# Moving work between engines in a four-stage transformer block: ternary weights on ScalarE, routing weights applied at the end, a half-empty weight chunk in one block

## The chip, the cores and the metric

One core of a Trainium2 chip runs the whole program in one launch. The metric is device time in microseconds (us), from the start of an execution to its end, as the median of a few executions of the same program. The engines are named as in the profile: PE (TensorE, matrix products; PEld is its weight load), DVE (VectorE), ACT (ScalarE), POOL (GpSimd) and SP (SyncE, which here only starts transfers). Each engine runs its own list of instructions in order, and they wait for each other by semaphores.

## The reference

The input is x, 4 sequences of 256 tokens with 256 features. Four stages follow, each on the layer-normed x and each added back with a gate tanh(g):

```python
x = x + tanh(g_xattn[0]) * L0_xattn(layernorm(x), ctx_2048, mask, ...)   # 16 heads, 64 keys, masked
x = x + tanh(g_ffn[0])   * L0_ffn(layernorm(x), w1, b1, ln_g, ln_b, w2, b2)
x = x + tanh(g_xattn[1]) * L1_xattn(layernorm(x), ctx_2048, ...)         # int8 fake-quantised q and output
x = x + tanh(g_ffn[1])   * L1_ffn(layernorm(x), gate_w, expert_gate_up, ...)

# L0_ffn: ternary weights
def weight_quant(w):
    scale = 1.0 / clip(mean(abs(w)), 1e-05)
    return clip(round(w * scale), -1.0, 1.0) / scale
h = gelu(silu(act_quant(rms_norm(x)) @ weight_quant(w1).T + b1))          # 1024 inner
h = layer_norm(h, ln_g, ln_b)
y = act_quant(rms_norm(h)) @ weight_quant(w2).T + b2

# L1_ffn: 16 experts of 176, 4 per token, and one shared expert of 704
probs = softmax(x @ gate_w.T); topk_w, topk_idx = top_k(probs, 4)
topk_w = topk_w / topk_w.sum(-1)
shared = (silu(x @ sg.T) * (x @ su.T)) @ shared_down.T * sigmoid(x @ shared_gate_vec.T)
sparse = sum over experts e of (silu(x @ g[e].T) * (x @ u[e].T)) @ d[e].T * combine[:, e]
y = shared + sparse
```

## The kernel before

The 1024 tokens are eight tiles of 128 (t), two per sequence (b). Everything up to the routing of the last stage is cut into small pieces named by a stage and a sequence, such as `x1:0`. One string, `ORDER`, lists all pieces; each engine walks this same list and issues only its own part of each piece, so the string sets the order on every engine at once.

The first sixty microseconds hold the first attention for sequences 0 and 1. The pieces of it that matter here: `q0` (queries), `max0` (upper bounds of the logits, a DVE reduction L1202), `exp0` (logits on PE, exponentials on ACT L839), `pv0` (weighted values on PE), `o0` (division by the sums, DVE), `go` and `x1` (output projection, gate and residual; DVE L1222 and L1226), `h_stats`/`h_rows` (layer norm). Between them lie preparations: `ternary` (L1156 to L1177, the absolute sums of w1 and w2 on DVE, a tiny product on PE, L1865, that adds them up over partitions, and three passes that scale, clip and round 128x2048 numbers per matrix), `weights1` (the int8 weights of the second attention, DVE L1128 to L1154), and `ehi:e`/`elo:e`, which split expert e's weights into a high half (ACT L864) and a low half (DVE L1353) and store them for later.

The last stage begins with the router. Tokens' logits are made in two groups, tiles 0 to 3 and 4 to 7. `rz` subtracts the maximum and takes the exponentials on ACT; `rt` finds the top four on DVE; `rw` (`route_weights`, POOL) selects the four exponentials, sums them, raises the sum to a power, multiplies by the gate and writes the weight of each expert and each token's number behind the token's row. `sc` and `scatter_rows` (POOL, L745) then write each row four times to `xs` in memory, sorted by expert, 16 indirect transfers per group. The list of POOL is: scatter of group 0, `route_weights(1)`, scatter of group 1.

Meanwhile PE runs the shared expert, whose 704 hidden units lie in six chunks of 128; the last is half empty. Each chunk is run for two halves of the tokens, so n goes from 0 to 11. For each n, `gate_or_up` makes the gate block and the up block (six products of 128x512 each, L1950 to L1952), ACT applies silu (L995), DVE multiplies (L1587), ACT and DVE split the result into halves (L1002, L1595), and `shared_down` (twelve products of 128x256, L1964 to L1966) adds it to the output. Between these DVE does one piece of `tile_tables` per n, which tells for each of the 47 tiles of sorted rows which expert it belongs to.

When all rows are scattered, SP reads them back transposed (L585), two tiles at a time, and the tile phase runs for 47 tiles: `gate_up` (PE L2019 to L2021), silu and split on ACT and DVE, transposes (L2031 to L2033), `tile_down` (L2050 to L2054), a scaling on ACT by the row's weight (L1038), and an indirect write to `ys` on POOL (L782). At the end the four parts of each token are read back and added (`add_parts`, L1665 to L1670, and L1692 to L1696, with one sum on POOL, L787).

## Time and profile before

| | us |
|---|---|
| median of 3 runs | 431.14 |
| lowest and highest run | 429.82, 431.62 |
| the profiled execution, its own time | 429.39 |
| its span, first to last instruction | 427.6 |
| busy: PE, DVE | 323.8, 312.0 |
| busy: ACT, POOL | 214.6, 172.5 |

The span is 1.8 us shorter than the time of the same execution, since something lies around it at start and end. No engine is busy all the time. In the page's 40 slices DVE is near full from about 21 us to 220 us, and PE from 280 us on. So the share of busy time of the whole run says little, and each stage is read by itself.

### The profile page before, as it was taken

To read this page: it belongs to the slowest core of one execution; us is meant where nothing else is said; L and a number is where in the kernel's file an instruction comes from. 1 tells how busy PE (TensorE), PEld (TensorE's weight loads), DVE (VectorE), ACT (ScalarE), POOL (GpSimd) and SP (SyncE) were. 2 spreads that over 40 slices of the span, in tenths; PEclk is the share of its full clock that TensorE was granted. 3 is DMA by queue.
4 is the path that set the end of the run, shared out by engine and by line. 5 is a ranking of instruction groups with operands and counts; after the bars stand their busy time and mean duration, and the time that the engine had idled before them with its cause. 6 is when DMAs were issued, how large, how long until landed. Compare 5 with 4: busy or idle time off the path is not lost.

```text
span 427.6 us, 7183 instructions
## 1 busy us (share of the span) xinstructions
PE 323.8 (76%) x2083; PEld 230.0 (54%) x2088; DVE 312.0 (73%) x820; ACT 214.6 (50%) x411; POOL 172.5 (40%) x270
## 2 busy tenths in 40 slices
PE   0659897677596655687798977999996899999800
PEld 0446695356384323474577855555554667777600
DVE  2689949959887989897957595588778755555555
ACT  1204245489964696754425332554543566666500
POOL 2560518610204342230222047787721456555542
PEclk9988699996588876895968665899999999999975
DMA  6995661387565000560540021355759566677654
GB/s 177 411 375 155 199 213 46 112 271 226 191 212 178 0 2 1 214 269 1 188 105 2 1 97 43 121 156 152 234 149 144 139 142 164 166 163 161 246 184 161
DMA packets 76454, 65.91 MB, mean 154 GB/s; under 512 B 49953, under 2 KB 68513, under 8 KB 75649
## 3 DMA queue, kind: packets, MB, share of 16 engines
q1 hardware_dynamic: 72624, 54.57, 43.3%
q0 software_dynamic: 3792, 10.88, 7.1%
q8 instruction: 19, 0.31, 0.3%
q14 instruction: 19, 0.15, 0.1%
HBM read 33.66 MB, written 27.18 MB: 142 GB/s over the span
## 4 chain that ended last, share of the span: by engine, by line
DVE 27%; PE 19%; issue 18%; POOL 15%; ACT 10%; DMA 7%; SPq 2%; POOLq 0%; ACTq 0%; DVEq 0%
POOL ys L782 6%; POOL xs L745 5%; PE ps L1803 3%; DVE mx L1202 3%; PE ps L1747 3%; DMA early<-xs 2%; DMA ys<-qhl,mid 2%; PE ps L1812 2%; ACT mid L849 2%; DVE bst L1071 2%; DMA early<-proj 1%; SPq L474 1%; ACT early L959 1%; PE ps L1712 1%; DVE early L1277 1%
## 5 line engine op out<-in xcount | busy, mean ns | idle before, releaser
L782 POOL DMA_INDIRECT ys<-qhl,mid x47 | 46.8, 995 | 50.0 <-ACT qhl L1038 35.5
L1653 DVE TENSOR_TENSOR late<-hT,late 128x176 f16<-128x176 f32 x47 | 16.9, 360 | 32.5 <-ACT late L1030 32.5
L745 POOL DMA_INDIRECT xs<-early,mid x32 | 33.8, 1057 | 10.3 <-issue 9.5
L647 POOL TENSOR_SCALAR ve<-mv 128x2 f32<-128x2 f32 x16 | 4.9, 304 | 79.3 <-DVE mv L1074 79.1
L2019 PE MATMUL ps<-early 128*128 x94 | 29.6, 315 | 6.8 <-DVE late L1653 4.2
L1038 ACT ACTIVATE qhl<-ps,wT 128x256 f32<-128x256 f32 x47 | 22.3, 474 | 21.1 <-PE ps L2054 17.0
L2021 PE MATMUL ps<-early 128*128 x94 | 29.4, 312 | 0.0
L2020 PE MATMUL ps<-early 128*128 x94 | 29.3, 312 | 0.0
L1202 DVE TENSOR_REDUCE mx<-ps 128x8 bf16<-128x512 f32 x32 | 20.4, 684 | 5.1 <-PE ps L1763 5.0
L1786 PE MATMUL ps<-qhl,early 128*128 128x256 f16 x64 | 19.6, 306 | 3.2 <-ACT PT L839 3.1
L1030 ACT ACTIVATE late<-hT 128x176 f16<-128x176 f32 x47 | 18.5, 393 | 6.7 <-DVE hT L1629 6.4
L798 ACT ACTIVATE hT<-ps 128x256 f32<-128x256 f32 x24 | 8.4, 380 | 23.0 <-PE ps L1712 22.8
L1950 PE MATMUL ps<-xhl,late 128*128 128x512 f16 x48 | 18.7, 390 | 1.4 <-issue 0.8
L1002 ACT ACTIVATE qhl<-oo 128x512 f16<-128x512 f32 x12 | 7.6, 630 | 23.9 <-DVE oo L1587 23.9
L1023 ACT ACTIVATE hT<-ps 128x176 f32<-128x176 f32 x47 | 14.8, 315 | 9.0 <-PE ps L2021 6.9
L1787 PE MATMUL ps<-qhl,early 128*128 128x256 f16 x64 | 19.3, 302 | 0.0
L1788 PE MATMUL ps<-qhl,early 128*128 128x256 f16 x64 | 19.3, 302 | 0.0
L1789 PE MATMUL ps<-mT,negs 128*128 128x256 bf16 x64 | 19.2, 299 | 0.0
L1951 PE MATMUL ps<-xhl,late 128*128 128x512 f16 x48 | 18.7, 389 | 0.0
L1952 PE MATMUL ps<-xhl,late 128*128 128x512 f16 x48 | 18.7, 389 | 0.0
L1803 PE MATMUL ps<-V,PT 128*128 128x34 f32 x128 | 17.8, 305 | 1.0 <-DVE X L1311 1.0
L1747 PE MATMUL ps<-hT,wT 128*128 128x256 f32 x32 | 14.5, 632 | 5.2 <-ACT hT L798 4.7
(313 smaller groups left out, 1072.5 us busy)
## 6 DMA issues: line engine op xcount, KB each, us to landing
early<-wx SPq DMA_DIRECT2D x10, 608.0 KB, 5.8
xs<-xhl SPq DMA_DIRECT2D x5, 1152.0 KB, 5.3
wx<-late SPq DMA_DIRECT2D x5, 608.0 KB, 3.3
wx<-xhl SPq DMA_DIRECT2D x5, 608.0 KB, 3.3
late<-experts SPq DMA_DIRECT2D x6, 384.0 KB, 4.8
early<-w SPq DMA_DIRECT2D x2, 1024.0 KB, 11.4
PT<-ys SPq DMA_DIRECT2D x2, 1024.0 KB, 8.4
early<-ys SPq DMA_DIRECT2D x4, 512.0 KB, 5.0
```

What stands on the lines that cost most here:

```text
L745: gp.indirect_dma_start(xs, bass.IndirectOffsetOnAxis(idx[:, t, k:k + 1], 0), XRi[:, t, :], None, bounds_check=XROWS - 1).then_inc(scat_do ...
L782: gp.indirect_dma_start(ys, bass.IndirectOffsetOnAxis(tok[:, i:i + 1], 0), oev[:, i % NOUT, :], None, bounds_check=TOP * B * S + NT * P - ...
L1038: nc.scalar.activation(oev[:, i % 4, :], ps[:, 6 + i % 2, 0:D], ACT.Copy, scale=cwt[:, i:i + 1]).then_inc(out_evac, 1)
L1202: v.tensor_reduce(mx[:, u, :].rearrange("p (i c k) -> p c i k", i=4, k=2)[:, c], ps[:, c, :].rearrange("p (i k m) -> p i k m", i=4, k=2), ...
L1747: ins = mm(ps[:, bank, c * S:(c + 1) * S], w[:, k, c * P:(c + 1) * P], hT[:, k, b * S:(b + 1) * S], start=k == 0, stop=k == KC - 1)
L1786: mm(o, high, qh[:, b % 2, c, :], start=True, stop=False)
L1787: mm(o, high, ql[:, b % 2, c, :], start=False, stop=False)
L1788: mm(o, low, qh[:, b % 2, c, :], start=False, stop=False)
L1803: ins = mm(ps[:, bank, VW * j:VW * (j + 1)], PT[:, b % 2, i, c, u * P:(u + 1) * P], V[layer][:, b, j, :], start=True, stop=True)
L2019: mm(o, x(0, k), w(0, k), start=k == 0, stop=False)
L2020: mm(o, x(1, k), w(0, k), start=False, stop=False)
L2021: ins = mm(o, x(0, k), w(1, k), start=False, stop=k == KC - 1)
```

## The change

There are four edits, and `ORDER` is rewritten around them.

1. The ternary weights. ACT now makes the absolute sums (`weight_sums`, a new piece `wsum`), rounds after scaling (`round_weights`, `wround`) and takes the rounding constant off again (`whole_weights`, in `clip`). DVE keeps the two small operations on the scale and one clipping pass per matrix.
2. The row weights. ACT writes the raw exponential of each expert into the row. The selected sum is formed once for all eight tiles on DVE, in `tile_tables`, and the token's factor `cs` is applied when the four parts are added. `route_weights` on POOL keeps only the count of ranks.
3. The last chunk of the shared expert. Its 64 gate rows and 64 up rows are loaded into one block of 128 by three transfers in place of one, so n = 10 and 11 have one block to compute where they had two, and the later steps handle 64 partitions.
4. The first gate block of the shared expert (`sh:0`) is issued after `wp:3`, ahead of the last transposes and logits, and its up block (`sh:1`) after the last logits. The pieces of `tile_tables` stand between DVE's product and the low half, where they stood behind the low half.

```diff
+            h_stats:0 constants h_rows:0 h_stats:1 keys0 h_tr:0 q0:0 qb0:0 max0:0 h_rows:1 values0 wsum h_tr:1
+            ternary max_tr0:0 q0:1 h_stats:2 qb0:1 exp0:0 wround max0:1 ehi:0 pv0:0 h_stats:3 max_tr0:1 elo:0
+            o0:0 o_tr:0 exp0:1 h_rows:2 h_tr:2 ehi:1 clip elo:1 pv0:1 o0:1 go:0 weights1 x1:0 keys1 q0:2 o_tr:1
...
+            p_tr:3 wp:3 x3:2 sh:0 x3:3 r_rows:2 r_tr:2 r_lo:2 router:2 lg:2 xhl:2 r_rows:3 r_tr:3 router:3 lg:3
+            sh:1 rz:1 r_lo:3 xhl:3 rt:1 sc:0 rw:1"""
...
+                for j in range(2):
+                    load(dst[:, :, 0, h * j:h * j + h], src[:, :, j, 0:h], ld_raw[c % 2])
+                load(raw[h:P, c % 2, KC * 2 * P:WC], experts[C0 + c][0:h, KC * 2 * P:WC], ld_raw[c % 2])
...
                 if g == 0:
-                    both(gp.memset(cnt[:, :, :, 0:E], 0.0), gp.tensor_tensor(csel[:, t, :], some, ex[:, t, 0:E], ALU.mult))
...
-                both(count(1, 0, 8), gp.tensor_tensor(cs[:, t].rearrange("p (a b) -> p a b", b=TPB),
...
-                link(gp.tensor_tensor(XRf[:, t, D:D + E], csel[:, t, :], cs[:, t].unsqueeze(2).broadcast_to([P, w, E]), ALU.mult))
+                    link(gp.memset(cnt[:, :, :, 0:E], 0.0))
+                link(gp.tensor_copy(cnt[:, 0, t, E:2 * E], some))
+                for j, d in enumerate((1, 2, 4, 8)):
+                    link(gp.tensor_tensor(cnt[:, (j + 1) % 2, t, E:2 * E], cnt[:, j % 2, t, E:2 * E],
+                                          cnt[:, j % 2, t, E - d:2 * E - d], ALU.add))
+                link(gp.tensor_tensor(XRf[:, t, D + E:D + 2 * E], cnt[:, 0, t, E - 1:2 * E - 1],
...
                 gp.wait_ge(idx_ready, g + 1)
+                gp.wait_ge(e_done, 3 * (g + 1))
...
                 nc.scalar.activation(ex[:, t, 20], lg[:, t, E], ACT.Exp).then_inc(e_done, 1)
+                nc.scalar.activation(XRf[:, t, D:D + E], lg[:, t, 0:E], ACT.Exp).then_inc(e_done, 1)
...
+            def weight_sums():
+                act.wait_ge(ld_ff, 32)
+                for w in range(2):
+                    nc.scalar.activation((w1q, w2q)[w][:, :, :].rearrange("p k n -> p (k n)"), wraw[:, w, :], ACT.Abs,
+                                         accum_out=wsum[:, w:w + 1]).then_inc(wsum_done, 1)
...
+                    nc.scalar.activation(wraw[:, w, :], wraw[:, w, :], ACT.Identity, bias=magic[:, 0:1],
+                                         scale=wsc[:, 1, w:w + 1]).then_inc(wsum_done, 1)
...
+                    nc.scalar.activation(dst[:, :, :].rearrange("p k n -> p (k n)"), wraw[:, w, :], ACT.Identity,
+                                         bias=minus[:, 0:1]).then_inc(wq_done, 1)
...
+            def clip_weights():
                 for w in range(2):
...
+                    v.tensor_scalar(wraw[:, w, :], wraw[:, w, :], MAGIC + 1.0, MAGIC - 1.0, ALU.min, ALU.max).then_inc(wsc_done, 1)
...
+                step(v.tensor_tensor(csel[:, :, :], msk[:, T:2 * T, :], ex[:, :, 0:E], ALU.mult))
+                step(v.tensor_reduce(cs[:, :], csel[:, :, :], axis=AX.X, op=ALU.add))
+                step(v.reciprocal(cs[:, :], cs[:, :]))
+                step(v.tensor_scalar(cs[:, :], cs[:, :], tgo[:, 1:2], None, ALU.mult))
...
+                else:
+                    if n == 2:
+                        tables = tile_tables()
+                    next(tables)
                 shared_low(n)
...
+                a = done(v.tensor_tensor(p[:, 0, :], p[:, 0, :], p[:, 1, :], ALU.add))
+                dve.wait_ge(pre, a)
                 dve.wait_ge(pair_done, t + 1)
...
+                v.scalar_tensor_tensor(yo[:, u, :], p[:, 0, :], cs[:, u:u + 1], X[:, u, :], ALU.mult, ALU.add).then_inc(fin_done, 1)
...
+                elif stage == "sh":
+                    pe.wait_ge(tr_evac["R"], T // 2)
+                    pe.wait_ge(max_done, 2 * KC * T)
+                    pe.wait_ge(wh_done, 1)
+                    pe.wait_ge(wl_done, 1)
+                    gate_or_up(0, b)
...
-                gate_or_up(n, 0)
-                if n >= 2:
-                    pe.wait_ge(h32_done, n - 1)
-                gate_or_up(n, 1)
+                if n:
+                    gate_or_up(n, 0)
+                if 0 < n < NSH - 2:
+                    if n >= 2:
+                        pe.wait_ge(h32_done, n - 1)
+                    gate_or_up(n, 1)
...
             pe.wait_ge(h32_done, NSH - 1)
+            pe.wait_ge(me_lo, E - NE - 1)
```

What `ORDER` does is best seen on the engines. DVE before, from the values of the first attention to the first `o0`; `wsum` and `wsc` belong to the ternary weights, `early` at 128x2048 is a weight matrix, `mx` are the maxima of sequence 1:

```order
L1125 COPY mid<-ps 128x512 x2
L1160 TENSOR_REDUCE wsum<-early 128x1 x2
L1163 TENSOR_SCALAR wsc<-ps 128x2
L1166 RECIPROCAL wsc<-wsc 128x2
L1169 TENSOR_SCALAR early<-early,wsc 128x2048 x2
L1172 TENSOR_SCALAR early<-early 128x2048 x2
L1175 TENSOR_SCALAR early<-early 128x2048 x2
L1534 SCALAR_TENSOR_TENSOR qhl<-ps,qhl 128x256 x2
L1202 TENSOR_REDUCE mx<-ps 128x4x2 x4
```

The same place of DVE in the changed kernel:

```order
L1153 COPY mid<-ps 128x512 x2
L1187 TENSOR_SCALAR wsc<-ps 128x2
L1190 RECIPROCAL wsc<-wsc 128x2
L1098 BN_STATS bst<-X 128x6 x2
L1101 BN_AGGR mv<-bst 128x2 x2
L1562 SCALAR_TENSOR_TENSOR qhl<-ps,qhl 128x256 x2
L1221 TENSOR_REDUCE mx<-ps 128x4x2 x4
```

Eight long instructions are gone from this place, two of which come back later as the clipping. ACT in the changed kernel, from the first query copy on, where the three pairs at 128x2048 are new:

```order
L815 ACTIVATE qhl<-ps 128x512
L894 ACTIVATE early,wsum<-early 128x2048 x2
L794 ACTIVATE hT<-ps 128x2x128 x2
L827 ACTIVATE mT<-ps 128x256
L815 ACTIVATE qhl<-ps 128x512
L835 ACTIVATE PT<-ps,mbias 128x512 x4
L902 ACTIVATE early<-early,magic,wsc 128x2048 x2
L860 ACTIVATE late<-late 128x1216
```

The rounding pair stands ahead of the first expert's high half (L860), which followed the exponentials directly before. Between `o0:1` and `x1:0` DVE now has `weights1`, which stood ahead of `elo:1`:

```order
L1372 SCALAR_TENSOR_TENSOR xhl<-late,xhl 128x1216
L1231 TENSOR_SCALAR sm<-ps 128x16
L1232 RECIPROCAL rc<-sm 128x16
L1233 TENSOR_TENSOR oo<-ps,rc 128x256
L1159 TENSOR_REDUCE qs<-mid 128x2 x2
L1162 TENSOR_SCALAR qs<-qs 128x4
L1164 RECIPROCAL qs<-qs 128x4
L1168 TENSOR_SCALAR mid<-mid,qs 128x256 x4
L1173 TENSOR_SCALAR mid<-mid,qs 128x256 x4
```

POOL before, between the two groups of scatters (the DMA rows):

```order
L745 DMA xs<-early,mid 6016x288 x16
L717 TENSOR_TENSOR mid<-mid 128x64
L723 CAST mid<-mid 128x4x16
L724 TENSOR_TENSOR mid<-mid 128x4x8
L720 TENSOR_TENSOR mid<-mid 128x4x16
L725 TENSOR_TENSOR mid<-mid 128x4x4
...
L728 TENSOR_TENSOR cs<-cs,eh 128x4
L731 TENSOR_TENSOR early<-mid,c 128x4x16
L733 TENSOR_TENSOR cs<-cs 128x4
L734 TENSOR_SCALAR cs<-cs,tgo 128x4
L735 TENSOR_TENSOR early<-mid,cs 128x4x16
```

POOL in the changed kernel at the same place:

```order
L741 DMA xs<-early,mid 6016x288 x16
L725 CAST mid<-mid 128x4x16
L727 TENSOR_TENSOR mid<-mid 128x4x16 x4
L729 TENSOR_TENSOR early<-mid,c 128x4x16
L741 DMA xs<-early,mid 6016x288 x16
```

Fifteen instructions have become six. PE in the changed kernel after `wp:3`; `xhl,late` are products of the shared expert, `nrm` transposes, `gwt` the logits. Before, no such product stood ahead of the second `gwt` row:

```order
L1890 MATMUL ps<-xhl,late 128x512
L1891 MATMUL ps<-xhl,late 128x512
L1892 MATMUL ps<-xhl,late 128x512
L1749 MATMUL ps<-c,nrm 128x128 x4
L1849 MATMUL ps<-gwt,hT 128x17 x4
L1877 MATMUL ps<-idh,early 128x128 x8
L1749 MATMUL ps<-c,nrm 128x128 x4
L1849 MATMUL ps<-gwt,hT 128x17 x4
L1890 MATMUL ps<-xhl,late 128x512
```

Six of the twelve products now stand ahead of the last transposes, the other six right behind the last logits.

Two more moves matter further on. `elo:2` stood between `values1` and `f_up:0` on DVE and now stands after `f_rows:1`. `ehi:6` stood between the two squares of the feed-forward norm on ACT and now follows `f2_tr:0`.

## Rows read from the trace of the kernel before

**Rows 1.** Chain that ended last: start, us, what; four places.
```profile
26.47 4.40 DVE wsum L1160 x2
...
78.98 1.33 DVE late L1353
...
284.04 1.07 POOL mid L720
...
289.00 1.50 POOL early L731
...
319.88 8.94 DMA early<-xs
```
**Rows 2.** Window, length, busy (count): PE, PEld, DVE, ACT, POOL; PEclk, DMA, GB/s.
```profile
249.00:271.00 22.00, 16.41 (x88) 10.96 (x88) 15.30 (x73) 7.97 (x20) 15.40 (x30) 0.53 0.12 47
281.00:311.00 30.00, 29.22 (x183) 17.26 (x181) 24.58 (x39) 14.05 (x21) 24.25 (x31) 1.00 0.65 192
```
**Rows 3.** DVE in order of time: start, us, instruction, [idle before it].
```profile
44.30 1.39 DVE L1353 SCALAR_TENSOR_TENSOR late<-late 128x1216 f16<-128x1216 f32 x1
...
48.10 1.27 DVE L1131 TENSOR_REDUCE qs<-mid 128x2 f32<-128x512 f32 x2
...
52.45 0.35 DVE L1154 TENSOR_SCALAR rbb<-rbb,gts 128x256 f32<-128x256 f32 x1
...
58.69 0.42 DVE L1214 TENSOR_TENSOR oo<-ps,rc 128x256 f32<-128x256 f32 x1
...
62.87 0.88 DVE L1226 SCALAR_TENSOR_TENSOR X<-th,tgo,X 128x256 f32<-128x256 f32 x2
```
**Rows 4.** PE in order of time, its wait for the absolute sums.
```profile
30.91 0.59 PE L1865 MATMUL ps<-wsum,late 128*128 128x2 f32 x2 [4.73 <-DVE wsum L1160]
```
**Rows 5.** The load of both weight matrices: its issue; then KB each, us to landing.
```profile
10.21 0.96 SPq L474 DMA_DIRECT2D early<-w  x2
...
early<-w SPq DMA_DIRECT2D x2, 1024.0 KB, 11.4
```
**Rows 6.** ACT in order of time, first attention and first feed-forward.
```profile
19.01 0.60 ACT L819 ACTIVATE qhl<-ps 128x512 f16<-128x512 f32 x1 [2.14 <-PE ps L1747]
...
39.48 1.21 ACT L864 ACTIVATE late<-late 128x1216 f16<-128x1216 f32 x1
...
81.67 1.06 ACT L959 ACTIVATE early<-early 128x1024 f32<-128x1024 f32 x1 [2.31 <-DVE early L1267]
```
**Rows 7.** POOL in order of time: the row weights of group 1, then its first scatter.
```profile
282.67 0.33 POOL L717 TENSOR_TENSOR mid<-mid 128x64 f32<-128x64 bf16 x1
...
286.11 0.29 POOL L720 TENSOR_TENSOR mid<-mid 128x64 f16<-128x64 f16 x1
...
292.23 1.09 POOL L745 DMA_INDIRECT xs<-early,mid  x1 [0.82 <-POOL early L735]
```
**Rows 8.** DVE in order of time, beside those row weights.
```profile
283.10 0.75 DVE L1595 TENSOR_TENSOR qhl<-oo,qhl 128x512 f16<-128x512 f32 x1 [0.70 <-ACT qhl L1002]
...
284.03 0.93 DVE L1473 TENSOR_TENSOR PT<-c,mid 128x736 f32<-128x736 f32 x1
...
288.92 1.42 DVE L1359 SCALAR_TENSOR_TENSOR early<-mid,early 128x1216 f16<-128x1216 f32 x1
```
**Rows 9.** PE in order of time: last transposes, n = 1 gate, first tiles.
```profile
260.38 1.11 PE L1712 MATMUL ps<-c,nrm 128*128 128x128 f32 x4 [1.97 <-DVE nrm L1191]
...
273.49 0.39 PE L1950 MATMUL ps<-xhl,late 128*128 128x512 f16 x1 [0.60 <-ACT xhl L798]
...
319.36 0.32 PE L2019 MATMUL ps<-early 128*128 x1 [0.52 <-DMA early<-xs]
...
329.24 0.32 PE L2019 MATMUL ps<-early 128*128 x1 [1.17 <-DMA early<-xs]
```
**Rows 10.** DVE: the shared expert's sums, then the last sum of the program.
```profile
320.96 1.66 DVE L1621 SCALAR_TENSOR_TENSOR X<-ps,sg,X 128x256 f32<-128x256 f32 x4
...
422.56 0.43 DVE L1696 TENSOR_TENSOR oo<-X,early 128x256 f32<-128x256 f32 x1
```

More of the change, by code:

```diff
@@ new lines, in flamingo_kernel @@
+            f_norm:0 ehi:5 pv0:2 f_stats:1 f2_rows:0 o0:2 o_tr:2 exp0:3 elo:5 f2_int:0 f2_tr:0 ehi:6 f_norm:1
+            pv0:3 ehi:7 elo:6 o0:3 go:2 f2_rows:1 elo:7 x1:2 f2_int:1 ehi:8 o_tr:3 elo:8 f_rows:2 go:3 f_tr:2
+            x1:3 f_up:2 down:0 f_rows:3 ehi:9 f_act:2 x2:0 f2_tr:1 x_rows:0 f_tr:3 f_up:3 f_stats:2 f_act:3
+            down:1 f_norm:2 x2:1 x_tr:0 q1:0 x_rows:1 f_stats:3 elo:9 x_tr:1 qb1:0 max1:0 max_tr1:0 f2_rows:2
+            f2_int:2 q1:1 qb1:1 exp1:0 f2_tr:2 down:2 f_norm:3 x2:2 f2_rows:3 x_rows:2 pv1:0 max1:1 x_tr:2 o1:0
@@ L1959, in shared_down @@
                 c, hf = n // 2, n % 2
-                high, low = (w[:, c % 2, KC * 2 * P:WC] for w in (wh, wl))
+                r = used(n)
+                high, low = (w[r, c % 2, KC * 2 * P:WC] for w in (wh, wl))
                 for u in range(4):
```

177 lines of the change are left out of this document (82 added, 95 removed).

## The prediction
> **What bounds the kernel now.** I read the chain of waits first. It runs through DVE for the first third, through POOL at the end of the router, and then through the first read of the sorted rows [rows 1]. In it the reader is to see four places that the change touches: the absolute sums (26.47), an expert's low half (78.98), the row weights of group 1 (284.04 and 289.00), and the read at 319.88 whose landing starts the tiles. The table by windows comes second [rows 2]. In 249 to 271 no engine is full: PE is busy 16.41 of 22 us at a granted clock of 0.53. In 281 to 311 PE is busy 29.22 of 30 us, at 1.00. So in the first window waits decide, and in the second POOL's chain and PE's work run side by side, and gain is to be had only as far as both become shorter. Then I read each engine in order of time at those places.
>
> **Absolute sums on ACT.** They now take DVE 4.40 us on the chain [rows 1], and PE waits 4.73 us for them, until 30.91 [rows 4]. ACT makes 512 columns in 0.60 us and 1216 in 1.21 us [rows 6], so a column costs (1.21 - 0.60) / 704 = 0.87 ns, and 2048 columns 1.21 + 832 x 0.87 ns = 1.93 us. The two loads are issued from 10.21 on and land 11.4 us later [rows 5], with the issue itself at about 21.9. Two sums end then at 25.8, with a little other work ahead 26.2, where DVE ended at 30.87: 4.7 us less. The rounding pair costs ACT another 2 x 1.93 = 3.9 us. It stands ahead of the expert's high half at 39.48 [rows 6]. The exponentials before that come some 4.4 us earlier, at 35.1; the pair fills that up to 39.0, and the half ends at 40.2. The low half on DVE, now at 44.30 [rows 3], follows at 40.3: 4.0 us gained, 0.7 given back. That ACT is covered holds only while DVE doesn't wait for that half; a rounding pair that was late by x would cost x here. The clipping pair and the third pass lie beside DVE's and PE's attention work, and I cost them at nothing; uncovered they would cost up to 2 x 1.93 us on ACT.
>
> **weights1 between o0:1 and x1:0.** `o0:1` starts at 58.69 now and ends at 59.1 [rows 3]; by the 4.0 and a small loss it ends at 55.3. Now `weights1` (48.10 to 52.80, 4.7 us) follows, and `x1:0` can't start before 55.3 + 4.7 and its own small steps: 60.7, where it started at 62.87. Of the 4.0 us 2.1 are left. Behind it wait the layer norm and with it all engines.
>
> **elo:2 and ehi:6 moved.** The low half, 1.33 us on the chain [rows 1], leaves the way to `f_up:0`, for whose result ACT waits 2.31 us until 81.67 [rows 6]. PE's products come only some 0.8 us earlier, so that is the value: 2.9 in all. `ehi:6`, 1.21 us on ACT, leaves the norm's way; taking 0.7 gives 3.6. From both sides: with the moved pieces late elsewhere 1.5, with everything realised 4.7 + 1.3 = 6. I take 3.5.
>
> **Row weights on POOL.** From the first instruction of the row weights at 282.67 to the first scatter of group 1 at 292.23 are 9.56 us [rows 7], all of them on the chain. Six instructions stay: a cast, four steps of the count, one product. At best each is as short as the 0.29 us of a count step [rows 7], with gaps and the wake of 0.82 us: 3.0 us. At worst each is as long as the slowest of its kind, four steps at 1.07 [rows 1], the product at 1.50 [rows 1]: 6.9 us with cast and wake. The gain lies between 2.7 and 6.6; I take 5.0, nearer the short end since of the four count steps three were short and one long. DVE's new sum, reciprocal and product (about 1 us together) stand in the shared loop near n = 10, where PE has room only if DVE keeps pace.
>
> The two long links stand beside DVE instructions that read two operands: 284.04 to 285.11 on POOL beside 284.03 to 284.96 on DVE, and 289.00 to 290.50 beside 288.92 to 290.34 [rows 1, 8]. That agrees with the Trainium skill, SBUF - State Buffer, section on who interferes with whom, by which such a VectorE instruction and a GpSimd one that reads SBUF shut each other out for the whole instruction. By it all six links could be held, since DVE is still at its tables and low halves there: the saving would be 2.7; with none held it would be 6.6.
>
> The held case as this kernel's own mechanism: DVE is busy 24.58 of 30 us [rows 2], so four of five links that fall at random meet something, and the rows show two long ones beside DVE and a short one at 286.11. Then 2.7 is saved, the tiles come 2.7 rather than 3.7 earlier, and the time is 1.0 above mine, 425.2. I give it 0.15 of the forecast's chance, whose own range holds it.
>
> **Scatter and PE side by side.** The 16 scatters of group 1 keep their pace, so the read behind them (8.94 us, [rows 1]), for which PE waits until 329.24 [rows 9], comes up to 5.0 us earlier. PE must also be done. Its work gets shorter by two up blocks of the last chunk: in 281 to 311 PE makes 183 instructions in 30 us [rows 2], and one n has 12 of 512 columns and 12 of 256, so n takes 30 / 183 x 24 = 3.9 us, and its 12 wide ones take two thirds of that. The 2 x 6 that go are 2.6 us of PE, but ACT's and DVE's work for n = 10 and 11 hardly falls. The wait of 1.97 us ahead of 260.38 [rows 9] takes in the six products of the first gate block, 1.3 us at full clock and 2.6 at half, of which I count 0.5 net as a gain for the loop, which then waits for ACT's exponentials (273.49, 0.60 us idle). PE is thus 3.1 us earlier at 319.36. At 329.24 it had 1.17 us idle; without it and the 2.5 to 3.1 us, PE could start at about 325.6. POOL allows 324.2, PE 325.6: 3.7 us earlier. Bounds: 1.0, if the loop is held by DVE's tables (0.93 us each, [rows 8]) standing now ahead of the low half, for which PE's down products wait; 5.5, if the loop gains elsewhere. The tables fall into waits of DVE for ACT of 0.70 us (283.10, [rows 8]), so I cost them at nothing; fully in the way they are ten times 0.25 us, 2.5 us.
>
> Three transfers in place of one add about 1 us of SP's time, behind other loads and long ahead of the need for the last chunk; nothing.
>
> **The end.** The final sum is one instruction of 0.43 us (422.56, [rows 10]). It becomes a plain addition and a fused multiply and add on the way; of the latter kind four take 1.66 us (320.96, [rows 10]), 0.42 each. The extra dependency between the two costs a wait: +0.3, between 0 and +0.7. Others of the eight lie ahead of the last read.
>
> **Sum.** -3.5 - 3.7 + 0.3 = -6.9 us. The profiled execution took 429.39 us (span 427.6), 1.75 below the median of 431.14. 429.39 - 6.9 = 422.5; as a median 424.2.
>
> **Rivals.** *The early gain is lost.* If ACT with its new 11.6 us (six passes of 1.93) delays exponentials or copies, or `weights1` stays in the way of `x1:0`, only the middle and the end count: 431.14 - 3.7 + 0.3 = 427.7. For it: the chain of the first 130 us changes engine often, and each change can eat what the one before gave; against it: ACT waits 4.73 us behind the sums along with PE.
>
> *The middle is hidden.* The shared loop holds PE until 329, or the transposed read takes longer when it starts earlier. Then 431.14 - 3.5 + 0.3 = 427.9. For it: PE is at 29.22 of 30 us [rows 2]. Against it: 12 products are gone from just this stretch.
>
> *PE keeps full clock early.* If the absent waits of 4.73 us and after [rows 4] keep the granted clock from falling between 28 and 52 us, PE's attention work there costs less, by about 3.5 us: 420.6. For it: waits and low clock stand together in the rows of 249 to 271, where it is 0.53 [rows 2]. Against it: DVE sets the pace on the chain there, which gains nothing from PE.
>
> The Trainium skill, ScalarE: Activation LUTs, section on what ACT_TABLE_LOAD costs, puts a switch of function set at about 2.66 us. No switch shows at the new places in the list of instructions, as absolute value and identity are said there to be in every set; with one switch each way the sum would be an estimated 5.3 us less good.
>
> *Slower.* The shared loop starts at the low clock. The clock was 0.53 in 249 to 271 and 1.00 later [rows 2]. With `sh:0` taken from behind the last logits, PE's work there is spread thinner and the full clock may come later. An n of 3.9 us costs 3.9 us more at half the clock, and PE bounds it (29.22 of 30 us). Two n at the low clock, 7.8 us, eat the gain of 6.9; from there on the kernel is slower, and with three it takes 3 x 3.9 - 6.9 = 4.8 us more, 435.9. Against it: the first products come earlier and there is more work, not less, just before the loop.
>
> **How the numbers follow.** Forecast 0.50 (424.2, own range 421.5 to 427); early gain lost 0.19 (427.7); middle hidden 0.12 (427.9); clock kept 0.10 (420.6); slower 0.09 (435.9). The range of 419.5 to 430.0 takes in the first four but for their edges, and leaves the slower case out. A difference of 0.5%, 2.2 us, is about what a measurement can tell from none; the bounds are 429.0 and 433.3. Faster: 0.50 + 0.10 and two thirds of the two middle cases, 0.20, are 0.80. Same: the rest of them, 0.11, and 0.02 of the last: 0.13. Slower: 0.07.
>
> **What would show it.** In the changed profile: PE's tiny product of the absolute sums at about 26 rather than 30.91, with ACT ahead of it; the low half of expert 0 near 40.3; `x1:0` near 60.7 and the silu of `f_act:0` near 78.5 rather than 81.67; the gap between the last scatter of group 0 and the first of group 1 at 3.0 to 6.9 us, four to five if I'm right; the third pair of tiles starting some 7 us before 329.24, of which 3.5 from the early part; six passes of ACT at 1.9 us; a full clock in the shared loop. Wrong would be: a wait of DVE for ACT at expert 0's halves longer than 1 us, PE waiting for the low halves in the loop, or a clock under 1.00 from n = 2 on.

## The result, and the profile after

The changed kernel takes 428.33 us (median of 12 runs, 425.37 to 431.66); the kernel before, in 12 runs beside it, 431.11 us. The ratio is 0.9937, 95% interval 0.991 to 0.9965. Beside the experiments it was timed again: 0.9889 (0.9846 to 0.9932). It is faster, by 2.7 and 4.8 us by these two ratios, where 6.9 were forecast. Ratios leave out slow executions, over 1.5% above the fastest of the same kernel; medians keep them.

| | before | after |
|---|---|---|
| span of the profiled execution | 427.6 | 426.6 |
| busy: PE, DVE | 323.8, 312.0 | 318.8, 305.6 |
| busy: ACT, POOL | 214.6, 172.5 | 227.4, 169.2 |

The load moved as said: 13 us onto ACT, 6 off DVE. Now the places of the forecast, in order. PE's wait for the absolute sums, 4.73 us until 30.91 in [rows 4], in the changed kernel (start, us, instruction, idle before it):

```profile
27.05 0.38 PE L1917 MATMUL ps<-wsum,late 128*128 128x2 f32 x2 [0.63 <-ACT early L894]
```

ACT in the changed kernel, the rounding pair and expert 0's high half (39.48 in [rows 6]):

```profile
33.84 4.07 ACT L902 ACTIVATE early<-early,magic,wsc 128x2048 f32<-128x2048 f32 x2
39.97 1.22 ACT L860 ACTIVATE late<-late 128x1216 f16<-128x1216 f32 x1 [2.06 <-DMA late<-wt]
...
81.35 1.06 ACT L984 ACTIVATE early<-early 128x1024 f32<-128x1024 f32 x1 [3.73 <-DVE early L1286]
```

DVE in the changed kernel, the low half of expert 0, and `x1:0` (44.30 and 62.87 in [rows 3]):

```profile
41.22 1.43 DVE L1372 SCALAR_TENSOR_TENSOR late<-late 128x1216 f16<-128x1216 f32 x1 [3.84 <-ACT late L860]
...
61.67 0.88 DVE L1245 SCALAR_TENSOR_TENSOR X<-th,tgo,X 128x256 f32<-128x256 f32 x2
```

In this pair of traces the gain melts: 3.9 us at the tiny product, 3.1 at the low half, 1.2 at `x1:0`, 0.3 at the silu of `f_act:0` (81.67 in [rows 6]). One pair misleads here, as the next section shows: this trace of the kernel before is the fastest of four up to `x1:1`. The bracket at 39.97 does name something that the forecast didn't have: ACT waits, not for work, but for a load. SP in the kernel before, then in the changed kernel, where each row is one group of issued transfers:

```profile
35.62 0.34 SPq L474 DMA_DIRECT2D late<-wt  x1
```

```profile
12.59 22.17 SPq L483 DMA_DIRECT2D wt<-experts  x20
34.80 1.69 SPq L483 DMA_DIRECT2D late<-experts  x3
36.69 0.34 SPq L483 DMA_DIRECT2D late<-wt  x1
```

Expert 0's last piece is issued behind twenty small transfers for all experts, at 36.69, and lands near 39.9.

POOL between the two groups of scatters in the changed kernel ([rows 7] and the chain in [rows 1] show it before):

```profile
280.97 0.70 POOL L725 CAST mid<-mid 128x64 f16<-128x64 bf16 x1
281.76 2.80 POOL L727 TENSOR_TENSOR mid<-mid 128x64 f16<-128x64 f16 x4
284.64 0.29 POOL L729 TENSOR_TENSOR early<-mid,c 128x64 f32<-128x64 f16 x1
285.74 1.34 POOL L741 DMA_INDIRECT xs<-early,mid  x1 [0.81 <-POOL early L729]
```

From 280.97 to 285.74 are 4.77 us, where 9.56 were: 4.8 saved, and 5.0 had been forecast. PE at the first tiles of the changed kernel (319.36 and 329.24 in [rows 9]), then three windows of it with the columns of [rows 2]:

```profile
314.54 0.47 PE L2063 MATMUL ps<-early 128*128 x1 [2.83 <-DMA early<-xs]
...
324.67 0.32 PE L2063 MATMUL ps<-early 128*128 x1 [0.27 <-issue]
```

```profile
249.00:271.00 22.00, 18.58 (x101) 10.75 (x99) 13.86 (x69) 9.89 (x24) 12.93 (x17) 0.64 0.14 55
281.00:311.00 30.00, 28.20 (x178) 16.98 (x175) 26.18 (x44) 17.38 (x24) 22.60 (x22) 1.00 0.61 183
310.00:316.00 6.00, 2.93 (x18) 1.82 (x19) 4.91 (x10) 1.10 (x2) 0.00 (x0) 0.73 0.62 126
```

The tiles come 4.8 and 4.6 us earlier. PE now waits 2.83 us for the first rows, and in 310 to 316 it is busy 2.93 of 6 us at a clock of 0.73: there it has become the one that is early.

### The profile page after: what moved, and what is told of

Its sections match the earlier page's. It is cut to its first block, busy times and chain, and to the rows that moved or that the text cites. A ratio compares the mean times of both kernels' runs of the same rounds, so it can differ in the third digit from the quotient of the medians.

```text
span 426.6 us, 7157 instructions
## 1 busy us (share of the span) xinstructions
PE 318.8 (75%) x2071; PEld 224.7 (53%) x2076; DVE 305.6 (72%) x821; ACT 227.4 (53%) x421; POOL 169.2 (40%) x252
## 4 chain that ended last, share of the span: by engine, by line
DVE 26%; PE 25%; issue 13%; POOL 11%; ACT 10%; SPq 7%; DMA 7%; POOLq 0%; ACTq 0%; DVEq 0%
SPq L483 7%; POOL xs L741 6%; DMA ys<-qhl,mid 4%; DVE mx L1221 2%; PE ps L1784 2%; PE ps L2063 2%; PE ps L1840 2%; PE ps L2065 2%; PE ps L2064 2%; POOL ys L778 2%; PE ps L1849 1%; DVE early L1296 1%; PE ps L1770 1%; PE ps L1823 1%; ACT mid L845 1%
## 5 line engine op out<-in xcount | busy, mean ns | idle before, releaser
L741 POOL DMA_INDIRECT xs<-early,mid x32 | 36.5, 1141 | 10.3 <-issue 9.5
L2063 PE MATMUL ps<-early 128*128 x94 | 30.3, 323 | 9.0 <-DVE late L1685 5.0
L1065 ACT ACTIVATE qhl<-ps,wT 128x256 f32<-128x256 f32 x47 | 22.2, 473 | 21.1 <-PE ps L2098 15.8
L2065 PE MATMUL ps<-early 128*128 x94 | 30.1, 320 | 0.0
L2064 PE MATMUL ps<-early 128*128 x94 | 30.1, 320 | 0.0
L2063 PEld LDWEIGHTS ps<-early 128*128 128x128 f16 x94 | 9.2, 98 | 18.9 <-issue 15.2
L1692 DVE COPY late<-ps 128x384 f16<-128x384 f16 x47 | 16.7, 355 | 1.6 <-PE ps L2077 1.1
L1890 PE MATMUL ps<-xhl,late 128*128 128x512 f16 x44 | 17.7, 401 | 0.2 <-ACT xhl L794 0.2
L1029 ACT ACTIVATE qhl<-oo 128x512 f16<-128x512 f32 (+1 forms) x12 | 7.5, 629 | 19.1 <-DVE oo L1617 19.1
L1891 PE MATMUL ps<-xhl,late 128*128 128x512 f16 x44 | 17.7, 402 | 0.0
L1892 PE MATMUL ps<-xhl,late 128*128 128x512 f16 x44 | 17.7, 402 | 0.0
```

Of the source, the lines that this page charges most:

```text
L741: gp.indirect_dma_start(xs, bass.IndirectOffsetOnAxis(idx[:, t, k:k + 1], 0), XRi[:, t, :], None, bounds_check=XROWS - 1).then_inc(scat_do ...
L1065: nc.scalar.activation(oev[:, i % 4, :], ps[:, 6 + i % 2, 0:D], ACT.Copy, scale=cwt[:, i:i + 1]).then_inc(out_evac, 1)
L2063: mm(o, x(0, k), w(0, k), start=k == 0, stop=False)
L2064: mm(o, x(1, k), w(0, k), start=False, stop=False)
L2065: ins = mm(o, x(0, k), w(1, k), start=False, stop=k == KC - 1)
```

## Where the time goes, stretch by stretch

Executions of one program differ in when the first keys start (11.2 to 12.9 us) and by up to 1.6 us in a stretch after, so stretches are compared over all traces of this case. The marks are the starts of DVE's residual sums (`x1:1`, `x3:1`, `x3:2`), of PE's first product of the third pair of tiles and of the last of the 47 tiles (the expectations call this one tile 45, and the one two ahead of it tile 43). "The edit" is in the first three rows the changed order with the ternary weights on ACT, in the fourth all of the change's middle edits together, in the fifth the chunk in one block, in the last the row weights. Traces of experiments that alter a stretch in another way are left out of its row. Each entry is a range over traces, and its mean.

| stretch, us | without the edit | with it |
|---|---|---|
| first keys to `x1:1` | 62.3 to 64.5, 63.6 (4 traces) | 60.6 to 63.1, 61.8 (9) |
| `x1:1` to `x3:1` | 153.8 to 154.1 | 153.3 to 154.5 |
| `x3:1` to `x3:2` | 27.7 to 27.9, 27.8 (3) | 24.0 to 25.1, 24.4 (10) |
| `x3:2` to third pair of tiles | 73.1 to 74.2, 73.8 (8) | 69.4 to 73.7, 71.8 (9) |
| third pair to the last tile | 72.9 to 73.7, 73.3 (6) | 74.0 to 75.7, 75.1 (7) |
| last tile to the end | 25.3 to 25.8, 25.4 (7) | 25.4 to 26.8, 26.0 (10) |

By the means -1.8, 0, -3.4, -2.0, +1.8 and +0.6 make -4.8 us. By the two traces each of the two kernels alone, the spans fell from 428.5 to 425.7, and the first row is then -0.3 in place of -1.8: the ranges of the first and the fourth row overlap. The third row, the largest, is no term of the forecast; the other rows together are -1.4. Its two marks, on DVE, in the kernel before and in the changed kernel:

```profile
227.75 1.01 DVE L1311 SCALAR_TENSOR_TENSOR X<-ps,dq,xbp 128x256 f32<-128x256 f32 x2
...
255.63 0.87 DVE L1311 SCALAR_TENSOR_TENSOR X<-ps,dq,xbp 128x256 f32<-128x256 f32 x2
```

```profile
228.12 0.87 DVE L1330 SCALAR_TENSOR_TENSOR X<-ps,dq,xbp 128x256 f32<-128x256 f32 x2
...
253.01 0.87 DVE L1330 SCALAR_TENSOR_TENSOR X<-ps,dq,xbp 128x256 f32<-128x256 f32 x2
```

The places of the early forecast, as means over the 4 and 9 traces of the first row:

| from the first keys to, us | without | with | difference | forecast |
|---|---|---|---|---|
| product of the sums | 20.1 | 15.8 | -4.3 | -4.7 |
| low half of expert 0 | 33.8 | 30.0 | -3.8 | -4.0 |
| `x1:0` | 52.8 | 50.1 | -2.6 | -2.1 |
| `x1:1` | 63.6 | 61.8 | -1.8 | |
| silu of `f_act:0` | 71.6 | 69.0 | -2.6 | -3.6 |
| first residual sum of the feed-forward | 138.4 | 136.5 | -1.9 | |

## The experiments

### The early edits alone, the middle edits alone

`early_only` is the kernel before with the ternary weights on ACT and the new order up to the router. `mid_only` is the changed kernel with the old order there:

```diff
-            h_stats:0 ... values0 wsum h_tr:1 ternary max_tr0:0 q0:1 h_stats:2 qb0:1 exp0:0 wround max0:1 ehi:0
+            h_stats:0 ... values0 h_tr:1 ternary max_tr0:0 q0:1 qb0:1 exp0:0 ehi:0 max0:1
+                    v.tensor_reduce(wsum[:, w:w + 1], wraw[:, w, :], axis=AX.X, op=ALU.add,
```

Expected of `early_only`: 

> The kernel before with the first edit alone: absolute sums, rounding and last pass of the ternary weights on ACT, and the changed order up to the router of the last stage; row weights, last chunk and the place of the first gate block as before. Theory (the early gain is lost on the way: 5.5 us at the product of the sums, 3.1 at expert 0's low half, 1.2 at x1:0, nothing from 70 us on): the time is that of the kernel before within 1 us, ratio 0.998 to 1.002. Rival (the forecast's early term is real and the loss lies at the end): 3 us faster, ratio near 0.993. In the trace the theory wants the product of the sums near 27, x1:0 near 61.7, and the first residual sum after 70 us (73.7 before) within 0.5 us.

Expected of `mid_only`: 

> The changed kernel with the ternary weights on DVE again and the order of the kernel before up to the last rows of the router: row weights at the end, last chunk in one block, first gate block ahead of the last logits, tables ahead of the low half. Theory (all of the gain is from these): ratio 0.992 to 0.995, as the changed kernel. Rival (the early edit also gives): 0.997 or more.

Measured: `early_only` 0.9874 (0.9835 to 0.9913), `mid_only` 1.0015 (0.9986 to 1.0044). Both theories fell. My theory after the first comparison of traces, that the early gain was gone, was wrong; the middle edits are what brings nothing. In `mid_only` the work between the scatters falls as in the changed kernel, from 286.67 to 291.73:

```profile
286.67 0.70 POOL L725 CAST mid<-mid 128x64 f16<-128x64 bf16 x1
287.45 3.09 POOL L727 TENSOR_TENSOR mid<-mid 128x64 f16<-128x64 f16 x4
290.62 0.30 POOL L729 TENSOR_TENSOR early<-mid,c 128x64 f32<-128x64 f16 x1
291.73 1.01 POOL L741 DMA_INDIRECT xs<-early,mid  x1 [0.81 <-POOL early L729]
```

Yet the span is 432.2 us. So the saving is real and given back.

### The same kernels again

Expected of `after_again`: 

> The changed kernel again, for comparison within these runs and for a second trace. Theory 1 (the 1.3 us that the value products of sequence 2 or 3 at 234 us gained were a matter of the granted clock in one execution): the products at 234 take 3.7 or 5.0 us as it falls, and the differences after 230 us between two traces of one kernel reach 1 to 2 us. Theory 2 (systematic): they take 3.7 us again. Ratio 0.991 to 0.9965 as before.

Expected of `before_again`: 

> The kernel before again, for a second trace. If the clock at 234 us is systematic, its 32 value products there take 5.0 us again; if it falls as it may, 3.7 is as likely. The scatters of both groups should again take 33 to 34 us in all if their slower pace in the changed kernel (36.5) is the change's doing.

Measured: `after_again` 0.9889 (0.9846 to 0.9932), `before_again` 431.21 us in its one run. The value products of sequence 2 took 3.71 us again, and in `before_again` 4.70, in `mid_only`, with the early order of the kernel before, 4.69 (5.04 in the first trace). So the difference belongs to the order, not to one execution. PE's rows of them in the kernel before and in the changed kernel:

```profile
234.31 5.04 PE L1803 MATMUL ps<-V,PT 128*128 128x34 f32 x32
```

```profile
233.52 3.71 PE L1840 MATMUL ps<-V,PT 128*128 128x34 f32 x32
```

Windows of 4 and 8 us, first of the kernel before:

```profile
226.00:230.00 4.00, 3.86 (x20) 2.74 (x21) 3.68 (x10) 1.13 (x4) 0.15 (x1) 0.57 0.00 0
...
234.00:242.00 8.00, 8.00 (x55) 7.38 (x53) 3.58 (x11) 2.93 (x7) 0.00 (x0) 0.65 0.01 2
```

and of the changed kernel, at the same place of the program:

```profile
226.00:230.00 4.00, 3.66 (x28) 2.63 (x28) 3.97 (x12) 1.90 (x6) 0.00 (x0) 1.00 0.00 0
...
234.00:242.00 8.00, 8.00 (x59) 6.83 (x59) 5.28 (x18) 3.12 (x8) 0.00 (x0) 0.79 0.01 2
```

In the same run of products 20 and 28 are made in 4 us, at a clock of 0.57 and of 1.00 (between the two levels of 1.2 and 2.4 GHz the mean says how long each held). The scatters took 33.8 us in `before` (mean 1057 ns), 36.5 in the changed kernel (1141 ns).

### One low half moved

```diff
-            ... x_rows:1 f_stats:3 x_tr:1 qb1:0 elo:9 max1:0
+            ... x_rows:1 f_stats:3 elo:9 x_tr:1 qb1:0 max1:0
```

Expected of `before_elo9`, the kernel before with this line alone: 

> The kernel before with one move alone: elo:9 stands ahead of x_tr:1 instead of behind qb1:0, as in the changed kernel. Theory A (this move shifts DVE's and PE's work a little before 190 us, and by that the granted clock doesn't fall between 225 and 230 us; it is what most of the early edit's 4.7 us is): about 3 us faster, ratio 0.991 to 0.995, and the stretch from X at 228 to X at 256 takes 24.8 us in place of 27.8. Theory B (the clock there depends on the whole early edit): ratio 0.998 to 1.002, the stretch 27.8 us.

Expected of `early_elo9_back`, the early edits with this line undone: 

> The early edit alone (ternary weights on ACT, changed order up to the router) with elo:9 back at its old place behind qb1:0. Theory A: 3 us of the 5 us gain are lost, ratio 0.993 to 0.998, the stretch from X at 228 to X at 256 takes 27.8 us. Theory B: ratio 0.985 to 0.991 as with it moved, the stretch 24.8 us.

Measured: 0.995 (0.9923 to 0.9976) with the stretch at 25.0 us in place of 27.8; and 0.9908 (0.9881 to 0.9935) with 24.3. In `before_elo9` a window at the same place of the program, at a clock of 1.00 where it was 0.57, and PE's value products that took 4.7 to 5.0:

```profile
227.00:231.00 4.00, 3.66 (x28) 2.66 (x28) 3.96 (x12) 1.86 (x6) 0.00 (x0) 1.00 0.00 0
...
234.51 3.71 PE L1803 MATMUL ps<-V,PT 128*128 128x34 f32 x32
```

Theory A holds in its first half: the move alone brings the clock back, and about 2 us with it. It falls in its second: undoing it among the early edits costs nothing in the stretch, and the ratio is within the interval's width of `early_only`'s. Either shift of the work before 190 us is enough to change the sequence of granted clocks behind it. What in the shift does it, the traces don't tell; the time it gives is real, but it is not something that the edits were shaped for. For the forecast it is luck.

### The row weights alone, the chunk alone

Both on top of `early_only`. `rw_only` takes edit 2 alone, `chunk_only` edit 3 alone:

```diff
+                    load(dst[:, :, 0, h * j:h * j + h], src[:, :, j, 0:h], ld_raw[c % 2])
+                load(raw[h:P, c % 2, KC * 2 * P:WC], experts[C0 + c][0:h, KC * 2 * P:WC], ld_raw[c % 2])
+                if n < NSH - 2:
+                    gate_or_up(n, 1)
```

Expected of `rw_only`: 

> The early edit and the row weights edit together (raw exponentials in the rows, token factor at the end), with the last chunk in two blocks, the first gate block behind the last logits and the tables behind the low half, as before the change. The early edit alone gave 0.987 and 0.991. Theory (the row weights save 4.4 us between the groups of scatters, but PE's work for the shared expert then sets the start of the tiles, and the end costs 0.8): last scatter 4 us earlier against the first, third pair of tiles 0 to 1.5 us earlier, end 0.8 later; ratio 0.986 to 0.992, no gain over the early edit. Rival (they bring their saving through to the tiles): third pair 3 us earlier, ratio 0.981 to 0.986. It also tells whether the two closely following reads of token parts and the longer wait for tile writes near the end (5.7 us for two tiles against 4.5) come with the row weights or with the chunk.

Expected of `chunk_only`: 

> The early edit and the last chunk in one block (three transfers in place of one), row weights on POOL, first gate block and tables as before the change. Theory (POOL's chain is late here, so 2.6 us less of PE's work brings nothing; and three transfers in place of one shift SP's queue, so that the two reads of token parts near the end follow each other at once and hold the tile writes longer): third pair of tiles within 0.5 us, tiles 43 to 45 take 5.7 us in place of 4.5; ratio 0.990 to 0.994, 1 us worse than the early edit alone. Rival (the longer wait comes with the row weights): tiles 43 to 45 take 4.5 us, ratio 0.987 to 0.991.

Measured: 0.9914 (0.988 to 0.9948) and 0.9914 (0.9879 to 0.9949), each no better than `early_only`. From `x3:2` to the third pair of tiles 73.9 and 74.2 us, as without them (73.8); only together, 71.8. In `rw_only` the last scatter starts at 306.9, but the first tile only at 316.4, 9.5 us later, where elsewhere it is 6.1 to 6.6: PE comes from the shared expert's products without a pause. The last group of them stands, as in every kernel here, behind the first tiles:

```profile
319.12 0.27 PE L1999 MATMUL ps<-late,qhl 128*128 128x256 f16 x1 [0.79 <-DVE qhl L1617]
```

In `chunk_only` the first tile (314.6) follows the last scatter (308.5) by 6.1 us, and PE has been free for only 0.25 us.

So two chains of nearly the same length run side by side. Counted from `x3:2`, in the traces named:

| us from `x3:2` to | last scatter | PE done with what stands ahead of the tiles |
|---|---|---|
| no middle edit (6 traces) | 57.5 to 57.9 | 63.2 to 63.7 |
| `rw_only` | 54.0 | 63.7 |
| `chunk_only` | 58.4 | 64.2 |
| all middle edits (8) | 54.0 to 56.1 | 58.4 to 59.4 |
| all, tables behind the low half | 54.0 | 60.6 |

The row weights shorten POOL's chain. The chunk in one block does not shorten PE's by itself: PE makes 12 products fewer and waits 2.5 us for DVE's halves. It is the last two rows that have PE done earlier, and what they add to `rw_only` and `chunk_only` is the first gate block ahead of the last logits; that edit was not run alone. With all edits PE waits 1.8 to 3.0 us for the first rows, so POOL sets the start there. The issue of the two reads of token parts in `chunk_only` came out as expected: with the chunk in one block they follow each other at once. SP in the kernel before, and in `chunk_only`:

```profile
392.02 1.64 SPq L474 DMA_DIRECT2D PT<-ys  x2
```

```profile
388.43 0.93 SPq L483 DMA_DIRECT2D PT<-ys  x2
```

and ACT in `chunk_only` waits for a tile write behind them:

```profile
396.66 0.47 ACT L1085 ACTIVATE qhl<-ps,wT 128x256 f32<-128x256 f32 x1 [2.65 <-DMA ys<-qhl,mid]
```

In `rw_only` the issue took 1.29 us and the wait was 2.29, so the row weights have a part in it too.

### The reads of token parts

Expected of `parts_split`: 

> The changed kernel with the reads of the first half of the token parts (two of 1024 KB, issued one behind the other at the end of the tile phase) made four of 512 KB, issued one behind each of the last four transposed reads. Theory (these reads hold up the tile writes; ACT waited 2.65 us for one, and that is where the middle edits' gain goes): tiles 44 and 45 follow each other by 1.7 us and not 3.9, the kernel is 1.5 to 2.5 us faster than the changed kernel, ratio 0.984 to 0.989 against the kernel before. Rival (the tail waits for something else, the last writes or the last reads): the tiles come closer but the end doesn't, ratio as the changed kernel's, 0.989 to 0.994.

```diff
-            for b in range(2):
-                load(parts[0][:, TPB * b:TPB * (b + 1)], yv[:, TPB * b:TPB * (b + 1)], ld_batch[b])
+                if j >= 40:
+                    t = (j - 40) // 2
+                    load(parts[0][:, t], yv[:, t], ld_batch[t // TPB])
```

Measured: 0.9894 (0.9868 to 0.992), the changed kernel's. Third pair to last tile took 75.7 us: ACT waited for tile writes four times, earlier (0.85, 1.25, 2.52, 0.80), and the gain was none. Bringing the reads forward only moved the wait. The opposite edit:

```diff
             for b in range(2):
+                if b:
+                    sp.wait_ge(*written(37))
```

Expected of `read_delay`: 

> The changed kernel with the second of the two 1024 KB reads of token parts held until the write of tile 37 has landed, so that they don't follow each other at once. Theory (two close reads hold the tile writes): ACT's longest wait for a tile write falls from 2.3 to 2.9 us to under 2, tiles 43 to 45 take 4.5 to 5 us in place of 5.6, total 0.5 to 1.5 us faster than the changed kernel (0.989 to 0.994), so 0.986 to 0.991. Rival (a read of 1024 KB holds the writes by itself): the wait is only split in two, same total.

Measured: 0.9843 (0.9809 to 0.9876). SP and ACT in `read_delay`:

```profile
388.42 6.95 SPq L483 DMA_DIRECT2D PT<-ys  x2
```

```profile
394.79 0.47 ACT L1067 ACTIVATE qhl<-ps,wT 128x256 f32<-128x256 f32 x1 [0.80 <-DMA ys<-qhl,mid]
```

Up to the last tile's first product the longest wait of ACT for a tile write is 0.81 us. It was, in the kernel before and in the changed kernel:

```profile
399.16 0.47 ACT L1038 ACTIVATE qhl<-ps,wT 128x256 f32<-128x256 f32 x1 [1.50 <-DMA ys<-qhl,mid]
```

```profile
397.15 0.47 ACT L1065 ACTIVATE qhl<-ps,wT 128x256 f32<-128x256 f32 x1 [2.65 <-DMA ys<-qhl,mid]
```

Third pair to last tile takes 72.9 us, 2.2 less than the mean, and so it does in the last experiment below. The rival, that the wait is only split, falls. The ratios alone, 0.9843 against 0.9889 and 0.9937, would leave the smaller difference open; the traces show the place. The theory holds for this stretch: close reads are where the 1.8 us went. What it is worth in all is less sure, for in the same two traces the third pair came late. From `x3:2` to the last tile both take 145.9 us, the six traces of all middle edits with close reads 145.0 to 148.4, in the mean 146.8.

### The tables behind the low half, weights1 back

Expected of `tables_behind`: 

> The changed kernel with the pieces of the tile tables behind the low half again, as before the change. Theory (tables ahead of the low half make DVE denser, and the scatters of group 1 slower: 22.7 or 21.4 us for 16, against 20.9): the scatters take 21 us or less, and the third pair of tiles comes 0.5 to 1.5 us earlier unless PE holds it; total within 1 us of the changed kernel. Rival (PE bounds the loop and the tables in front were what took the wait out of PE's way): the last product of the shared expert and the first tile come 1 to 2 us later.

```diff
-                    next(tables)
                 shared_low(n)
+                    next(tables)
```

Measured: 0.9864 (0.9832 to 0.9895), no slower than the changed kernel. The four count steps took 1.7 us busy against 2.6; the 32 scatters took 35.8, within the 35.2 to 37.0 of the others with all middle edits. From `x3:2` to the third pair 71.8 us, the mean of the others. The rival is right on PE, which is done ahead of the tiles at 60.6 in place of 58.4 to 59.4, and takes the first tile without a wait. But the first tile isn't later for it, since the last scatter is at 54.0, the early end of its range. A gain isn't shown.

Expected of `w1_back`: 

> The changed kernel with weights1 back ahead of elo:1, where it stood before the change. Theory (behind o0:1 its 4.7 us stand in the way of x1:0 and the second keys): x1:0 comes 1 to 2 us earlier counted from the start of the keys, since DVE waits 6.2 us for ACT ahead of elo:1 and has room there; total 0 to 2 us faster than the changed kernel. Rival (the second keys and values wait for PE's clock and gate work): x1:0 earlier, the residual sum at 74 us the same, total the same.

```diff
-ehi:1 clip elo:1 pv0:1 o0:1 go:0 weights1 x1:0
+ehi:1 clip weights1 elo:1 pv0:1 o0:1 go:0 x1:0
```

Measured: 0.9923 (0.9885 to 0.9961); first keys to `x1:0` 51.0 us against 50.2 and 50.8 in the changed kernel, to `x1:1` 62.0. The theory (1 to 2 us earlier) falls: the place of `weights1` was not the bound.

### Expert 0's data first

```diff
+            load_tail(0, tail_first)
 ...
             load_raw(0)
+            for e in range(1, E):
+                load_tail(e, we_ready)
             load_raw(1)
```

Expected of `expert0_first`, on the changed kernel: 

> The changed kernel with expert 0's data loaded ahead of the other experts' tails: SP issues the one tail of expert 0, then its weights, then the other tails. Theory (ACT waits 2.06 us for this load ahead of expert 0's high half at 39.97, and DVE, PE and the exponentials of sequence 1 stand behind it): the high half starts by 38 us, the low half on DVE 2 us earlier, and of these 2 us 1 to 2 are left at x1:0; total 0 to 1.5 us faster than the changed kernel (0.989 to 0.994), since gains ahead of 70 us have so far shrunk. Rival (the exponentials of sequence 1 wait for the maxima or PE): low half earlier, x1:0 the same.

Expected of `early_expert0`, on `early_only`: 

> The early edit alone, with expert 0's data loaded ahead of the other experts' tails; row weights, last chunk, first gate block and tables as before the change. Theory (the middle edits bring nothing to the end, the early edit does, and expert 0's load was what held it): the first keys to the first residual after 70 us take 59 to 60 us, ratio 0.979 to 0.986, as fast as the changed kernel with the same load order (0.982) or faster. Rival (the middle edits do bring 1 us or more once the early part is fast): ratio 0.986 or more.

Measured: 0.9818 (0.974 to 0.9897) and 0.9848 (0.9807 to 0.9888). SP and ACT in `expert0_first`:

```profile
13.32 2.39 SPq L484 DMA_DIRECT2D wt<-experts  x1
15.75 10.90 SPq L484 DMA_DIRECT2D late<-experts  x3
30.11 0.34 SPq L484 DMA_DIRECT2D late<-wt  x1
```

```profile
34.63 4.07 ACT L911 ACTIVATE early<-early,magic,wsc 128x2048 f32<-128x2048 f32 x2
38.60 1.20 ACT L869 ACTIVATE late<-late 128x1216 f16<-128x1216 f32 x1
```

The cast now stands directly behind the rounding pair, with no bracket. First keys to `x1:1` take 59.3, 59.5 and (below) 58.3 us, where the changed order took 60.6 to 63.1: 2.8 us by the means, and they last: in `x1:1` to `x3:1` nothing is given back (153.2 to 154.4). That is more than the 1 to 2 us expected. The ratios alone tell these kernels neither from `early_only` and the changed kernel nor, for `early_expert0`, the theory from its rival (0.986); the stretches do the first. So the early gain was held by SP's queue.

### Both together

Expected of `expert0_delay`, the changed kernel with expert 0 first and the second read held: 

> The changed kernel with both: expert 0's data first and the second read held until the write of tile 37. Theory: the sum of the two, ratio 0.976 to 0.983, and faster than both kernels of the comparison. Rival (each gives nothing more than the other): 0.984 or more.

Measured: 421.67 us, 0.9773 (0.9725 to 0.982), where the kernel before took 431.82 in the same runs. The theory holds. It is faster than both kernels, by 10 us than the one before; its span was 418.6 us in the profiled execution.

## Why the prediction was wrong, point by point

The sign was right and the time lay in the range, but the gain was forecast at 6.9 us and came out at less than half of it in the first comparison. Two steps failed most: that the scatters keep their pace (-3.7 at the third pair, -2.0 measured), and that what is gained there reaches the end (the tile phase, no term of the sum, took 1.8 back). Together the forecast's terms made -1.4 in place of -6.9 by the means over traces: -1.8 early, -0.2 from `x3:2` to the last tile, +0.6 at the end. The other 3.4 us came with the clock between `x3:1` and `x3:2`, at a place that no term names. That the sum of the means is -4.8, and that the time lies in the range, is in good part luck. Of its steps:

- **Absolute sums on ACT, -4.7 at PE.** A pass of sums took 1.89 to 1.91 us, one of rounding 2.08, one of the third kind 2.01 (1.93 forecast for all). -3.9 in the first pair of traces, -4.3 by the means.
- **"The half ends at 40.2", -4.0 at expert 0's low half.** The size held, -3.8 by the means (-3.1 in the first pair); the mechanism failed. I moved the cast to the end of ACT's work ahead of it and never asked when its data lands. The rounding pair was done at 37.91, 1.1 us ahead of the forecast's 39.0, but the data landed near 39.9 and the cast waited 2.06 us. One miss nearly made up for the other. In the kernel before the same load was issued at 35.62 and was hidden by the exponentials ahead of the cast, so its row has no idle bracket, and an idle bracket is what I looked for. `expert0_first` shows 2.8 us more behind the load.
- **weights1 between, 2.1 of 4.0 left.** 1.2 were left in the first pair, 2.6 by the means, and `w1_back` shows no gain from its old place.
- **elo:2 and ehi:6, to 3.6 at `f_act:0`.** This step failed: by the means 2.6 are left at the silu, no more than at `x1:0`, where the forecast added 1.5 (0.3 in the first pair). PE's products of `values1`, which I had only 0.8 us early, took 3.72 us in all traces without the edit, but 5.41 in five of the nine with it. The changed kernel and `read_delay` are the same program up to there and differ:

```profile
73.73 5.41 PE L1770 MATMUL ps<-mid,early 128*128 128x256 f32 x16
```

```profile
73.63 3.72 PE L1772 MATMUL ps<-mid,early 128*128 128x256 f32 x16
```

  The granted clock from 74 to 79 us is 0.67 in the first, and 1.00 from 74 to 77 in the second. The silu comes 69.8 us after the first keys in the five and 67.9 in the four. Of these 1.9 us 1.4 stand already at `x1:1`, ahead of the products, so the low clock takes about 0.5 there. The two moves weren't tested alone, and what took the 1.4 stays open.
- **Sum of the early edits, -3.5.** By the means -1.8 up to `x1:1`, and nothing after. The early edits measured -5.4 by ratio (-4.0 with elo:9 put back) all the same, for the clock between `x3:1` and `x3:2`, -3.4, comes with them. The rival that spoke of the clock had it at 28 to 52 us and at 3.5 us: its size, at another place.
- **Row weights, -5.0 between the scatters.** Measured -4.8 of 9.56. The rival with all links held by DVE (2.7 saved) is excluded; that some are held is likely, since with the tables behind the low half four links took 1.7 us in place of 2.6. This is the trace's agreement with the Trainium skill, SBUF — State Buffer, section on who interferes with whom.
- **"The 16 scatters keep their pace".** Failed: 32 of them took 36.5 us in place of 33.8 (35.2 to 37.0 over the traces with all middle edits, 33.8 to 34.3 without any). From `x3:2` to the last scatter 2.4 us were saved by the means, where the gap alone saved 4.8.
- **POOL and PE, 3.7 at the third pair.** The picture of two bounds side by side was right, but the other one holds. The forecast had POOL at -5.0 and PE, at about -3.6, as the bound. Measured are POOL at -2.4 and PE at -4.5, ahead of the first tile, and -2.0 at the third pair. PE's part does not come from the absent products of the chunk alone, as `chunk_only` shows.
- **What was missing altogether: the tile phase.** I carried the gain at the third pair to the end. 1.8 us were lost between there and the last tile, to the reads of token parts. I had weighed three transfers in place of one as "nothing", by SP's time alone.
- **The end, +0.3.** Measured +0.6, in its bounds of 0 to 0.7; DVE's last block took 7.09 us in place of 6.82.

The switch of ACT's function set that the prediction weighed is not there: both traces have 13 table loads of 1.28 us each.

## What to carry to other kernels

When work is moved away from in front of an instruction, ask what else that instruction waits for, and find the landing time of its data in the queue that loads it; a load that is just in time shows no wait and is still the next bound. Where two chains end together, an edit to one alone measures as nothing: try them together and apart. A gain ahead of a long steady phase is not yet a gain at its end, and a program's end deserves its own look: here the hold of one transfer until a later write landed made the tile phase 2.2 us shorter. And one pair of traces is not enough to say where a gain of a few us went: between two traces of the kernel before the first stretch differs by 1.6 us.

## What was not expected of the hardware

- Moving one low half of about 1.4 us on DVE by two places, before 190 us, changed the granted clock at 226 to 230 us from 0.57 to 1.00 and the stretch there from 27.8 to 25.0 us. The move alone has one trace. The 3 traces with neither it nor the early edits stand at 27.7 to 27.9, the 14 others at 23.9 to 25.1.
- Two reads of 1024 KB issued within 0.93 to 0.95 us held ACT 2.3 to 2.9 us for a tile write (7 traces), within 1.3 to 2.2 us 1.1 to 2.3 us (7), and within about 7 us 0.8 to 0.9 us (2).
- Indirect scatters on POOL took 1057 ns in the mean before and 1141 ns in the changed kernel, and single ones up to 1.86 us. Over all 17 traces 181 of 544 took more than 1.04 us, and each of these stands beside a DVE instruction that reads two operands from SBUF. Of the 124 that stand beside none, none did; 239 beside one kept their pace.
